# Gate, last linear layer and spread of a four-layer GNN in one stage instead of three

## The chip, the cores and the metric

The kernel runs on one core of one Trainium2 chip. The metric is the device time of a whole execution, in microseconds (us). TensorE is called PE here, VectorE DVE, ScalarE ACT, GpSimd POOL and SyncE SP. All numbers of the change's part of the program are read from one profiled execution of the kernel before.

## The reference, cut to what matters

Four graph layers over 1250 nodes with 1024 features follow each other, each with a residual. The change touches the end of the third (the gate) and the fourth:

```python
z = jnp.concatenate([u, x], axis=1) @ w_gate + b_gate     # third layer, after its relations
h = jnp.tanh(u) * z + x * (1.0 - z)
x = x + h                                                 # called x3 below
h = jnp.maximum(_layernorm(x, axis=-1), 0.0)              # fourth layer
h = jnp.einsum('nd,od->no', h, W) + b                     # "linear"; W is [out, in]
msg = norm[:, None] * h[col]                              # norm = dinv[row] * dinv[col]
out = jax.ops.segment_sum(msg, row, num_segments=num_nodes)   # "spread"
x = x + out
```

The half of z that comes from x is made earlier and lies in memory as `zx`. The spread is a product with a matrix of edge counts (1280 by 1280, in memory as `counts`), which earlier stages made.

## The kernel before, in words

Nodes are held in `X` as NT = 10 tiles (b = 0 to 9) of 128 rows; a feature row has KD = 8 blocks of 128. Products keep full precision by splitting an operand in two: `hi` is a rounded copy (an ACT copy into fp32r) and `lo` the remainder (a DVE subtraction), and a product is the sum of hi·hi, hi·lo and lo·hi. PE has eight banks `ps[0]` to `ps[7]` of 512 columns. Where a stationary operand must have features on its partitions, PE turns 128x128 blocks by a product with `ident` ("transposes"), four into one bank; ACT copies the bank to `hi` and DVE makes `lo` from bank and `hi`.

The order of each engine is written out by hand, engine by engine, in a `Block` for each stage; engines wait for one another by semaphores. Each stage is a `Phase`: at its end all engines meet in a barrier (line 66) and its semaphores are cleared. The three stages:

- `gate_phase`. SP loads the eight rows of gate weights (`w.load`, L211, four slots), then for each tile zx, h2 and x2 (L1933, two buffers). PE turns tile b+1 of `X` (L2006, banks 0 to 3, two tiles deep), then does tile b's 48 products (L2022, banks 4 to 7). ACT makes `hi` (L1951) and the tanh of the tile into `th` (L1954). DVE makes `lo` (L1967), adds zx to the product (L1987), mixes in four operations (L1992 to L1995) with x3 written back to `X`, and takes the layer norm's statistics (L167 to L169). At the end SP stores x3 (L1936).
- `linear_phase`. Starts with the norm's square root for all ten tiles (L172 to L181) and ACT's normalised tiles `l_h` (L189). SP loads all of W (L2047). PE turns two tiles of `l_h` (L110) and all 64 blocks of W as 16 groups of four (L2102, `g` 0 to 15), ACT copies them (L2060) and DVE subtracts (L2075). Only when all 16 groups are done PE starts the ten tiles' products (L143); it turns tile b+1 ahead of tile b. DVE adds the bias and scales by dinv into `X` (L2086, L2089).
- `spread_phase`. POOL loads `counts` in ten pieces of 640 KB (L2133), ACT and DVE split `X` into `y_hi` and `y_lo` (L2138, L2158). PE (L2173) first goes over k for the four output tiles 0 to 3 together, then takes tiles 4 to 9 one by one, 40 matmuls each. DVE scales and adds x3 (L2164), which SP loads back (L2146), and SP stores the result (L2151).

Of the kernel before, what the change touches and what calls it, by code (L numbers as in the profile page):

```python
# [80 lines left out]
class LayerNormRelu:  # L81
# [3 lines left out]
    def __init__(self, ctx, nc, tag, ps, deep=2):  # L85
# [7 lines left out]
        self.h = sb("h", [P, 2, D], F32)  # L93
        self.hi = sb("hi", [P, 2, KD, P], F32R)
        self.lo = sb("lo", [P, 2, KD, P], F32R)
# [55 lines left out]
class Norm:  # L151
# [26 lines left out]

    def scalar(self, act):
# [13 lines left out]
class Weights:  # L193


    def __init__(self, ctx, nc, tag, dram, width=D, slots=4):
# [3 lines left out]
        self.stage = ctx.enter_context(nc.sbuf_tensor(f"{tag}_stage", [P, slots, width], F32))  # L200
# [1706 lines left out]
def gate_phase(nc, a, t, cst, X, ps, st):  # L1907

    with Phase(nc) as ctx:
        def sb(name, shape, dt=F32):  # L1910
            return ctx.enter_context(nc.sbuf_tensor("z_" + name, shape, dt))

        def sem(name):
            return ctx.sem("z_" + name)

        w = Weights(ctx, nc, "zw", a["L2_gnn_w_gate"][0:D, :])
        hi, lo = sb("hi", [P, 2, KD, P], F32R), sb("lo", [P, 2, KD, P], F32R)
        th = sb("th", [P, 2, D])
        ins = {n: sb(n, [P, 2, D]) for n in ("zx", "h2", "x2")}
        arrived = [sem("in0"), sem("in1")]  # L1920
        s_turn, s_hi, s_lo, s_mm, s_th, s_z, s_x, s_out = (sem(n) for n in (
            "turned", "hi_out", "lo_out", "product_done", "tanh_ready", "z_ready", "x_ready", "x_out"))
        s_chain = sem("v_chain")
        block = ctx.enter_context(nc.Block())

        @block.sync
        def _(sp):
            w.load(sp)
            for b in range(NT):
                if b >= 2:  # L1930
                    sp.wait_ge(s_x, b - 1)
                for n in ins:
                    sp.dma_start(ins[n][:, b % 2, :], t[n][b * P:(b + 1) * P, :]).then_inc(arrived[b % 2], 16)  # L1933
            for b in range(NT):
                sp.wait_ge(s_x, b + 1)
                sp.dma_start(t["x3"][b * P:(b + 1) * P, :], X[:, b, :]).then_inc(s_out, 16)  # L1936
            sp.wait_ge(s_out, 16 * NT)

        @block.scalar
        def _(act):  # L1940
            for b in range(NT):
# [3 lines left out]
                for n in range(2):  # L1945
# [5 lines left out]
                    nc.scalar.activation(hi[:, b % 2, 4 * n:4 * n + 4, :].rearrange("p k n -> p (k n)"), ps[2 * (b % 2) + n][:, :], ACT.Copy).then_inc(s_hi, 1)  # L1951
                if b >= 2:
                    act.wait_ge(s_x, b - 1)
                nc.scalar.activation(th[:, b % 2, :], X[:, b, :], ACT.Tanh).then_inc(s_th, 1)  # L1954

        @block.vector
        def _(dve):
# [6 lines left out]
            def lows(b):  # L1964
                for n in range(2):
                    dve.wait_ge(s_hi, 2 * b + n + 1)
                    nc.vector.tensor_tensor(lo[:, b % 2, 4 * n:4 * n + 4, :].rearrange("p k n -> p (k n)"), ps[2 * (b % 2) + n][:, :],  # L1967
                                            hi[:, b % 2, 4 * n:4 * n + 4, :].rearrange("p k n -> p (k n)").bitcast(F32), ALU.subtract).then_inc(s_lo, 1)

            for b in range(NT + 1):  # L1970
# [3 lines left out]
                if b < NT:  # L1974
                    lows(b)
                if b == 0:
                    for k in range(2, KD):
                        w.part_lo(dve, k)
                if b >= 1:
                    c = b - 1  # L1980
                    u = c % 2
                    zx, h2, x2 = (ins[n][:, u, :] for n in ("zx", "h2", "x2"))
                    dve.wait_ge(arrived[u], 48 * (c // 2 + 1))
                    dve.wait_ge(s_mm, c + 1)
                    for n in range(2):
                        cut = slice(n * HALF, (n + 1) * HALF)
                        last = nc.vector.tensor_tensor(zx[:, cut], ps[4 + 2 * u + n][:, :], zx[:, cut], ALU.add)  # L1987
                    chain.up(last)
                    dve.wait_ge(s_chain, chain.n)
                    nc.vector.sem_inc(s_z, 1)  # L1990
                    dve.wait_ge(s_th, c + 1)
                    link(nc.vector.tensor_tensor(th[:, u, :], th[:, u, :], h2, ALU.subtract))  # L1992
                    link(nc.vector.tensor_tensor(th[:, u, :], th[:, u, :], zx, ALU.mult))
                    link(nc.vector.tensor_tensor(x2, x2, h2, ALU.add))
                    nc.vector.tensor_tensor(X[:, c, :], x2, th[:, u, :], ALU.add).then_inc(s_x, 1)  # L1995
                    dve.wait_ge(s_x, b)
                    st.tile(X, c, link)

        @block.tensor
        def _(pe):  # L2000
            def turn(b):
                for n in range(2):
                    if b >= 2:
                        pe.wait_ge(s_lo, 2 * (b - 2) + n + 1)
                    for k in range(4):
                        last = nc.tensor.transpose(ps[2 * (b % 2) + n][:, k * P:(k + 1) * P], X[:, b, (4 * n + k) * P:(4 * n + k + 1) * P], cst["ident"][:, :])  # L2006
                    last.then_inc(s_turn, 1)

            turn(0)
            for b in range(NT):  # L2010
# [4 lines left out]
                for k in range(KD):  # L2015
# [4 lines left out]
                    for x_, w_, f, e in ((hi, w.hi, k == 0, False), (hi, w.lo, False, False), (lo, w.hi, False, k == KD - 1)):  # L2020
                        for n in range(2):
                            last = nc.tensor.matmul(ps[4 + 2 * (b % 2) + n][:, :], x_[:, b % 2, k, :], w_[:, k, n * HALF:(n + 1) * HALF], start=f, stop=e)  # L2022
                last.then_inc(s_mm, 1)


def linear_phase(nc, a, t, cst, X, ps, st, dinv):

    with Phase(nc) as ctx:
        def sb(name, shape, dt=F32):
            return ctx.enter_context(nc.sbuf_tensor("l_" + name, shape, dt))  # L2030

        def sem(name):
            return ctx.sem("l_" + name)

        ln = LayerNormRelu(ctx, nc, "l3", ps)
        st.begin(ctx, "l3s")
        stage = sb("stage", [P, KD, D])
        w_hi, w_lo = sb("w_hi", [P, KD, D], F32R), sb("w_lo", [P, KD, D], F32R)
        bias = sb("bias", [P, D])
        s_in, s_bias = [sem(f"w_in{o}") for o in range(KD)], sem("bias_in")  # L2040
        s_turn, s_hi, s_lo, s_done, s_chain = sem("w_turned"), sem("w_hi_out"), sem("w_lo_out"), sem("read"), sem("v_chain")
        block = ctx.enter_context(nc.Block())

        @block.sync
        def _(sp):
            for o in range(KD):
                sp.dma_start(stage[:, o, :], a["L3_gnn_W"][o * P:(o + 1) * P, :]).then_inc(s_in[o], 16)  # L2047
            sp.dma_start(bias[:, :], row_broadcast(a["L3_gnn_b"], D)).then_inc(s_bias, 16)

        @block.scalar  # L2050
        def _(act):
            st.scalar(act)
            act_h(nc, act, ln, X, st, 0)
            act_h(nc, act, ln, X, st, 1)
            for g in range(2 * KD):
                o, n = g // 2, g % 2
                if g == 2:
                    ln.part_hi(act, 0)
                act.wait_ge(s_turn, g + 1)
# [241 lines left out]
```

## Time and profile before

| what | us |
|---|---|
| time, median of 3 runs (lowest, highest) | 2910.82 (2909.16, 2912.68) |
| the profiled execution's own time | 2918.1 |
| its span | 2916.3 |
| gate, first to last product | 2543.04 to 2660.8 |
| linear, first to last product | 2690.65 to 2806.8 |
| spread, first to last product | 2816.70 to 2910.55 |
| last DVE addition, then the last store and the end | 2910.65, 2916.3 |

The profiled execution took 7.3 us more than the median of the timed runs. Positions are microseconds from the start of its span. PE busy is the time in which a matmul record is open; the granted clock (PEclk) is a share of full speed, and its two levels are 0.50 (1.2 GHz) and 1.00 (2.4 GHz). A matmul of 128x512 starts every 0.227 us at the full clock and every 0.427 us at the half one, so two of them take 0.453 or 0.853.

### The profile page before, as it was taken

The numbers are of one execution on the slowest core, as the hardware profiler recorded it, in microseconds if no ns is written. First come the engines' busy times: TensorE is split into PE (matmuls) and PEld (weight loads), VectorE is DVE, ScalarE is ACT, GpSimd is POOL, SyncE is SP. The second block draws the span as 40 slices with busy tenths as digits, with TensorE's granted clock in tenths as the row PEclk, the third lists the DMA queues.
The fourth block names the chain that finished last, engine by engine and source line by source line (L and its number), as shares of the span: only waits on it lengthen the run. The fifth ranks groups of instructions, "written<-read, shape, count | busy, mean of one in ns | idle before, by whom it ended". The sixth has DMA issues, their size and how long they took to land. (4 is left out here: it accounts for less than half of the span.)

```text
span 2916.3 us, 36988 instructions
## 1 busy us (share of the span) xinstructions
PE 2449.7 (84%) x13188; PEld 1917.7 (66%) x13188; DVE 1664.1 (57%) x2450; ACT 998.2 (34%) x1937; POOL 1187.1 (41%) x1101
## 2 busy tenths in 40 slices
PE   2574666529699797899999999999999999897989
PEld 2563555414356476767888888888877777686877
DVE  7997999899622598342001144444446776676231
ACT  0332555334444432411112244333334444422110
POOL 0686777420371474000777434333326555300000
PEclk8687888759899899999999999999999999999999
DMA  3003555443444322442222455555546666545024
GB/s 101 1 28 96 147 148 148 70 119 104 138 123 138 97 60 80 145 153 76 92 76 91 134 170 170 169 169 167 169 142 181 180 201 186 182 159 192 1 105 128
DMA packets 203724, 367.23 MB, mean 126 GB/s; under 512 B 40347, under 2 KB 101522, under 8 KB 203414
## 3 DMA queue, kind: packets, MB, share of 16 engines
q1 hardware_dynamic: 147392, 223.46, 23.2%
q0 software_dynamic: 55072, 138.94, 18.0%
q10 hardware_dynamic: 1078, 2.47, 0.4%
q8 instruction: 106, 1.74, 0.3%
q14 instruction: 76, 0.62, 0.1%
HBM read 267.06 MB, written 96.18 MB: 125 GB/s over the span
## 5 line engine op out<-in xcount | busy, mean ns | idle before, releaser
L1886 PE MATMUL bank<-r_w_hi,r_hT_hi 128*128 128x512 f32 x1600 | 636.6, 398 | 10.9 <-DVE r_w_lo L1714 5.5
L1888 PE MATMUL bank<-r_w_hi,r_hT_lo 128*128 128x512 f32 x1600 | 627.9, 392 | 0.0
L1887 PE MATMUL bank<-r_w_lo,r_hT_hi 128*128 128x512 f32 x1600 | 627.6, 392 | 0.0
L1629 POOL DMA_INDIRECT r_got<-t_y,r_meta x392 | 400.5, 1022 | 486.4 <-PE bank L1856 335.5
L1758 DVE SCALAR_TENSOR_TENSOR r_got<-r_got,r_weigh,r_g_hi 128x512 fp32r<-128x512 f32 x392 | 277.8, 749 | 256.3 <-ACT r_g_hi L1664 255.6
L1886 PEld LDWEIGHTS bank<-r_w_hi,r_hT_hi 128*128 128x128 f32 x1600 | 303.1, 189 | 83.9 <-issue 12.5
L1888 PEld LDWEIGHTS bank<-r_w_hi,r_hT_lo 128*128 128x128 f32 x1600 | 302.7, 189 | 64.9
L1887 PEld LDWEIGHTS bank<-r_w_lo,r_hT_hi 128*128 128x128 f32 x1600 | 303.5, 190 | 60.3
L1714 DVE TENSOR_TENSOR r_w_lo<-r_stage,r_w_hi 128x512 fp32r<-128x512 f32 x160 | 108.3, 693 | 391.9 <-ACT r_w_hi L1647 391.4
L1283 POOL DMA_INDIRECT t_list<-rec,cell x160 | 215.2, 1345 | 285.9 <-issue 191.8
L1664 ACT ACTIVATE r_g_hi<-r_got,r_weigh 128x512 fp32r<-128x512 f32 x392 | 267.4, 719 | 186.6 <-DMA r_got<-t_y,r_meta 146.9
L1618 POOL DMA_INDIRECT r_weigh<-t_inv,r_meta x196 | 187.6, 957 | 301.8 <-DMA r_early<-in_L_gnn_b_gate_dram 239.6
L1653 ACT ACTIVATE r_y<-bank 128x512 f32<-128x512 f32 x160 | 95.4, 596 | 560.4 <-PE bank L1888 560.4
L763 POOL DMA_INDIRECT m_gl<-t_xl,lsrc x208 | 230.3, 1107 | 79.5 <-issue 63.1
L1855 PE MATMUL bank<-r_g_hi,r_one_hot 128*128 128x512 f32 x392 | 158.2, 403 | 19.9 <-DVE r_got L1758 19.5
L1856 PE MATMUL bank<-r_got,r_one_hot 128*128 128x512 f32 x392 | 153.5, 391 | 0.0
L1647 ACT ACTIVATE r_w_hi<-r_stage 128x512 fp32r<-128x512 f32 x160 | 100.8, 632 | 103.1 <-DMA r_stage<-in_L_gnn_weight_dram 54.6
L2133 POOL DMA_DIRECT2D f_c<-t_counts x10 | 5.4, 611 | 294.8 <-POOLq L66 294.8
L1081 PE MATMUL bank<-u_one_c,u_one_r 128*128 128x320 f16 x208 | 55.9, 363 | 79.2 <-DVE u_one_c L1003 61.5
L1855 PEld LDWEIGHTS bank<-r_g_hi,r_one_hot 128*128 128x128 f32 x392 | 73.7, 188 | 51.8 <-DVE r_got L1758 37.4
L343 POOL TENSOR_TENSOR e_put_src<-e_in_slot,e_src 128x512 f16<-128x512 f16 (+1 forms) x43 | 65.1, 1515 | 103.0 <-DVE e_in_slot L518 103.0
L1270 DVE CUSTOM_DVE_ANT_0 a_prod<-h,a_vec 128x1024 f32<-128x1024 f32 x20 | 24.5, 1226 | 139.7 <-ACT h L1260 139.4
(366 smaller groups left out, 4390.5 us busy)
## 6 DMA issues: line engine op xcount, KB each, us to landing
t_y<-r_y SPq DMA_DIRECT2D x160, 256.0 KB, 2.3
r_stage<-in_L_gnn_weight_dram SPq DMA_DIRECT2D x128, 256.0 KB
t_tiles<-u_pairs SPq DMA_DIRECT2D x52, 320.0 KB, 2.6
a_c_in<-t_tiles SPq DMA_DIRECT2D x128, 130.0 KB
m_xrq<-t_xr SPq DMA_DIRECT2D x208, 64.0 KB
t_x<-x SPq DMA_DIRECT2D x20, 512.0 KB, 5.9
t_counts<-a_c_out SPq DMA_DIRECT2D x64, 100.0 KB
q_p<-t_counts SPq DMA_DIRECT2D x10, 640.0 KB, 4.7
```

What stands on the lines that cost most here:

```text
L763: pool.indirect_dma_start(out=gl[:, n % NG, i, :], out_offset=None, in_=t["xl"][:, :], in_offset=bass.IndirectOffsetOnAxis(ap=lsrc[:, 4 * ...
L1283: pool.indirect_dma_start(out=t["list"][:, :], out_offset=bass.IndirectOffsetOnAxis(ap=keep["cell"][0:EP, c:c + 1], axis=0), in_=keep["rec ...
L1618: pool.indirect_dma_start(out=weigh[:, e:e + 1], out_offset=None, in_=t["inv"][:, :], in_offset=bass.IndirectOffsetOnAxis(ap=meta[:, e, 1: ...
L1629: pool.indirect_dma_start(out=got[:, slot, :].bitcast(F32), out_offset=None, in_=t[f"y{f}"][:, :], in_offset=bass.IndirectOffsetOnAxis(ap= ...
L1664: nc.scalar.activation(g_hi[:, (n * QT + j) % HB, :], got[:, slot, :].bitcast(F32), ACT.Copy, scale=weigh[:, e:e + 1]).then_inc(s_ghi, 1)
L1714: nc.vector.tensor_tensor(w_lo[:, n % KD, :], stage[:, n % WS, :], w_hi[:, n % KD, :].bitcast(F32), ALU.subtract).then_inc(s_wlo, 1)
L1758: nc.vector.scalar_tensor_tensor(out=got[:, slot, :], in0=got[:, slot, :].bitcast(F32), scalar=weigh[:, e:e + 1], in1=g_hi[:, (n * QT + j) ...
L1855: nc.tensor.matmul(ps[4 + n % 2][:, :], lhs, g_hi[:, (n * QT + j) % HB, :], start=(j == 0), stop=False)
L1856: last = nc.tensor.matmul(ps[4 + n % 2][:, :], lhs, got[:, (n % 2) * QT + j, :], start=False, stop=(j == QT - 1))
L1886: nc.tensor.matmul(ps[s % 4][:, :], hT_hi[:, k, rows], w_hi[:, k, :], start=(k == 0), stop=False)
L1887: nc.tensor.matmul(ps[s % 4][:, :], hT_hi[:, k, rows], w_lo[:, k, :], start=False, stop=False)
L1888: last = nc.tensor.matmul(ps[s % 4][:, :], hT_lo[:, k, rows], w_hi[:, k, :], start=False, stop=(k == KD - 1))
```

## The change

The three stages become one, `tail_phase`, with one barrier at its end. The order of work inside:

- Gate. PE turns the next tile into banks 0 and 1 alone, so it waits for `lo` of the tile before (`if b >= 1`). ACT's tanh and DVE's mix are done in place in `X`. In tiles 1 to 8 PE turns one group of W after the fourth of the eight k (`w_turn(b - 1)`), ACT and DVE split it into `wa_hi` and `wa_lo` (output columns 0 to 511) one tile later. SP loads W's rows into the gate weights' four stage slots as these come free. The norm's root and shift are made for tiles 0 to 7 (EARLY) before the last gate tile, for 8 and 9 (LATE) later. In the last tile PE turns the first two normalised tiles.
- Between gate and linear. Linear's tile 0 is done in two halves of 512 columns: the left one with `wa`, with the groups 8 to 15 of W turned between its steps; then the right one with `wb`, which lies where the gate's weights were. DVE does the last tile's mix in turns with the groups.
- Linear. DVE writes bias and dinv into a small buffer `v`; one tile later ACT writes `y_hi` (over `X`) and DVE `y_lo`.
- Spread. POOL loads pieces 0 and 1 of `counts` once x3 is done, and pieces 2 to 9 into the place of linear's weights when all of linear's products are done. PE begins with k = 0 and 1 for output tiles 0 and 1, then for 2 and 3, and goes on with k = 2.

Shapes, counts of products and matmuls, and the loop at the end over tiles 4 to 9 stay. The diff, cut:

```diff
-def gate_phase(nc, a, t, cst, X, ps, st):
+def tail_phase(nc, a, t, cst, X, x_at, ps, st, dinv, out):
...
+            if g < KD:
+                o, n, whi, wlo = g // 2, g % 2, wa_hi, wa_lo
+            else:
+                o, n, whi, wlo = 4 + g % 4, (g - KD) // 4, wb_hi, wb_lo
...
+        def w_bank(g):
+            return ps[2 + g % 2] if g < KD else ps[6 + g % 2]
...                                                       (SP)
+                if o < 4:
+                    sp.wait_ge(w.lo_out, 4 + o + 1)
+                else:
+                    sp.wait_ge(s_wturn, 2 * (o - 4) + 2)
+                sp.dma_start(stage[:, o % 4, :], a["L3_gnn_W"][o * P:(o + 1) * P, :]).then_inc(s_in[o], 16)
...
+                if b == 2:
+                    for o in range(4):
+                        l_row(o)
...                                                       (POOL)
+                if k == 0:
+                    pool.wait_ge(s_x, NT)
+                if k == 2:
+                    pool.wait_ge(ln.used, NT)
+                pool.dma_start(counts(k), t["counts"][k * P:(k + 1) * P, :]).then_inc(s_c[k], 16)
...                                                       (ACT, after the gate's tiles)
+            st.part_scalar(act, EARLY, 0)
+            act.wait_ge(st.s_ready, 1)
+            act_h(nc, act, ln, X, st, 0)
+            act_h(nc, act, ln, X, st, 1)
+            act.wait_ge(s_mm, NT - 1)
+            ln.part_hi(act, 0)
+            for g in range(KD, 2 * KD):
+                w_part(g)
...                                                       (DVE, after the gate's tiles)
+            ln.part_lo(dve, 0)
+            z(NT - 1)
+            for g in range(KD, 2 * KD):
+                w_part(g)
+                if (g - KD) % 2 == 0:
+                    mix(NT - 1, (g - KD) // 2)
...                                                       (PE)
-                    if b >= 2:
-                        pe.wait_ge(s_lo, 2 * (b - 2) + n + 1)
+                    if b >= 1:
+                        pe.wait_ge(s_lo, 2 * (b - 1) + n + 1)
...
+                pe.wait_ge(s_in[o], 16)
+                if g >= 2:
+                    pe.wait_ge(s_wlo, g - 1)
...
+                    if k == 3 and 1 <= b <= KD:
+                        w_turn(b - 1)
+                    if b == NT - 1 and k in (5, 6):
+                        pe.wait_ge(s_wlo, KD)
+                        ln.turn(pe, ident[:, :], k - 5)
...
+            pe.wait_ge(s_z, NT - 1)
+            for k in range(KD):
+                if k % 4 == 0:
+                    pe.wait_ge(ln.lo_ready, k // 4 + 1)
+                half_step(0, k, 0)
+                if k == 1:
+                    pe.wait_ge(s_z, NT)
+                if k >= 1:
+                    w_turn(KD + k - 1)
+            w_turn(2 * KD - 1)
+            for k in range(KD):
+                if k % 4 == 0:
+                    pe.wait_ge(s_wlo, KD + k + 4)
+                last = half_step(0, k, 1)
...
+            for first, ks in ((0, range(2)), (2, range(2)), (0, range(2, NT))):
+                for k in ks:
+                    pe.wait_ge(s_c[k], 16)
+                    pe.wait_ge(s_ylo, k + 1)
```

What PE has in a row at the end of the gate, before (L2022 gate products, L1909 and L2092 the ends and starts of stages, L110 and L2102 the turns of tiles and of W, L143 linear's products):

```order
L2022 MATMUL bank<-zw_lo,z_hi 128x512 x2
L2022 MATMUL bank<-zw_hi,z_lo 128x512 x2
L1909 UNCONDITIONAL_BRANCH
L2092 UNCONDITIONAL_BRANCH
L110 MATMUL bank<-ident,l_h 128x128 x16
L2102 MATMUL bank<-ident,l_stage 128x128 x64
L143 MATMUL bank<-l_w_hi,l_hi 128x512 x2
```

The same place in the changed kernel (L2238 gate products, L109 and L2209 the turns of tiles and of W, L2215 a half step of linear):

```order
L109 MATMUL bank<-ident,z_h 128x128 x8
L2238 MATMUL bank<-zw_hi,z_hi 128x512 x2
L2238 MATMUL bank<-zw_lo,z_hi 128x512 x2
L2238 MATMUL bank<-zw_hi,z_lo 128x512 x2
L2215 MATMUL bank<-z_wa_hi,z_hi 128x512
L2215 MATMUL bank<-z_wa_lo,z_hi 128x512
L2215 MATMUL bank<-z_wa_hi,z_lo 128x512
L2215 MATMUL bank<-z_wa_hi,z_hi 128x512
L2215 MATMUL bank<-z_wa_lo,z_hi 128x512
L2215 MATMUL bank<-z_wa_hi,z_lo 128x512
L2209 MATMUL bank<-ident,z_stage 128x128 x4
```

The turns of tiles moved ahead into the gate's last tile, and the block of 64 turns of W was cut into groups of four, of which eight stand in the gate and eight between linear's first half steps.

DVE at the same place, before (L1987 the last addition of zx, L1992 to L1995 its mix, L2075 the remainders of W):

```order
L1987 TENSOR_TENSOR z_zx<-bank,z_zx 128x512 x2
L1992 TENSOR_TENSOR z_th<-z_th,z_h 128x1024
L1993 TENSOR_TENSOR z_th<-z_th,z_zx 128x1024
L1994 TENSOR_TENSOR z_x<-z_x,z_h 128x1024
L1995 TENSOR_TENSOR x<-z_x,z_th 128x1024
L167 BN_STATS parts<-x 128x6
L168 BN_STATS parts<-x 128x6
L169 BN_AGGR mv<-parts 128x2
```

And in the changed kernel (L2100 the remainders of W; L2115, L2119, L2121 and L2126 the mix; L126 the remainder of a turned tile):

```order
L126 TENSOR_TENSOR z_lo<-bank,z_hi 128x512 x2
L2108 TENSOR_TENSOR z_zx<-bank,z_zx 128x512 x2
L2100 TENSOR_TENSOR z_wb_lo<-bank,z_wb_hi 128x4x128
L2115 TENSOR_TENSOR x<-x,z_h 128x1024
L2100 TENSOR_TENSOR z_wb_lo<-bank,z_wb_hi 128x4x128 x2
L2119 TENSOR_TENSOR x<-x,z_zx 128x1024
L2100 TENSOR_TENSOR z_wb_lo<-bank,z_wb_hi 128x4x128 x2
L2121 TENSOR_TENSOR z_x<-z_x,z_h 128x1024
L2100 TENSOR_TENSOR z_wb_lo<-bank,z_wb_hi 128x4x128 x2
L2126 TENSOR_TENSOR x<-z_x,x 128x1024
L2100 TENSOR_TENSOR z_wb_lo<-bank,z_wb_hi 128x4x128
```

The mix is spread over the groups of W, and the statistics of the last tile come behind them.

## Rows read from the trace of the kernel before

**Rows 1.** Chain that ended last, in order of time: start us, us, what

```profile
2810.55 6.10 DMA f_c<-t_counts
...
2816.70 93.86 PE bank L2173 x400
```

**Rows 2.** Busy time by stretch: us; PE, PEld, DVE, ACT, POOL; PEclk; DMA share; GB/s

```profile
2660.80:2690.65 29.85, 13.43 (x81) 10.98 (x80) 19.20 (x30) 15.00 (x24) 0.00 (x0) 0.77 0.52 200
2690.65:2806.80 116.15, 116.15 (x544) 96.68 (x544) 29.24 (x45) 17.66 (x26) 0.00 (x0) 1.00 0.00 1
2806.80:2816.70 9.90, 0.15 (x2) 0.00 (x1) 7.53 (x8) 6.57 (x7) 5.40 (x10) 0.62 0.59 209
2816.70:2823.30 6.60, 6.60 (x16) 5.17 (x17) 5.96 (x6) 3.00 (x4) 0.00 (x0) 0.54 1.10 417
2823.30:2910.55 87.25, 87.24 (x385) 71.89 (x383) 12.59 (x18) 0.00 (x0) 0.00 (x0) 1.00 0.41 135
```

**Rows 3.** Timeline of PE, gate's end to linear's second tile: start us, us, instruction

```profile
2660.32 0.61 PE L2022 MATMUL bank<-zw_hi,z_lo 128*128 128x512 f32 x2
...
2682.97 6.01 PE L2102 MATMUL bank<-ident,l_stage 128*128 128x128 f32 x40 [1.17 <-DVE l_w_lo L2075]
2690.65 0.73 PE L143 MATMUL bank<-l_w_hi,l_hi 128*128 128x512 f32 x2 [1.67 <-DVE l_w_lo L2075]
...
2701.67 1.03 PE L110 MATMUL bank<-ident,l_h 128*128 128x128 f32 x8
...
2713.45 1.03 PE L110 MATMUL bank<-ident,l_h 128*128 128x128 f32 x8
```

**Rows 4.** Timeline of PE, the gate's start

```profile
2543.04 1.19 PE L2022 MATMUL bank<-zw_hi,z_hi 128*128 128x512 f32 x2 [5.58 <-DVE z_lo L1967]
...
2554.21 0.68 PE L2022 MATMUL bank<-zw_hi,z_hi 128*128 128x512 f32 x2
```

**Rows 5.** Timeline of DVE in the gate: the first tiles

```profile
2552.88 1.23 DVE L219 TENSOR_TENSOR zw_lo<-zw_stage,zw_hi 128x1024 fp32r<-128x1024 f32 x1 [1.03 <-ACT zw_hi L215]
...
2558.24 1.29 DVE L1987 TENSOR_TENSOR z_zx<-bank,z_zx 128x512 f32<-128x512 f32 x2 [2.94 <-DMA z_x<-t_x]
2559.68 1.23 DVE L1992 TENSOR_TENSOR z_th<-z_th,z_h 128x1024 f32<-128x1024 f32 x1
2560.94 1.23 DVE L1993 TENSOR_TENSOR z_th<-z_th,z_zx 128x1024 f32<-128x1024 f32 x1
...
2566.29 1.29 DVE L1967 TENSOR_TENSOR z_lo<-bank,z_hi 128x512 fp32r<-128x512 f32 x2
...
2575.76 1.29 DVE L1967 TENSOR_TENSOR z_lo<-bank,z_hi 128x512 fp32r<-128x512 f32 x2
```

**Rows 6.** Splitting of W and of y: by line (busy us, mean ns) and timeline of DVE

```profile
L2060 ACT ACTIVATE l_w_hi<-bank 128x512 fp32r<-128x512 f32 x16 | 9.3, 608 | 4.1 <-PE bank L2102 4.1
...
2682.14 8.46 DVE L2075 TENSOR_TENSOR l_w_lo<-bank,l_w_hi 128x512 fp32r<-128x512 f32 x14
...
2811.22 11.44 DVE L2158 TENSOR_TENSOR f_y_lo<-x,f_y_hi 128x1024 fp32r<-128x1024 f32 x10 [2.15 <-ACT f_y_hi L2138]
```

**Rows 7.** Busy time by stretch, DMA around the gate's start (columns as in rows 2)

```profile
2555.00:2560.00 5.00, 5.00 (x28) 4.22 (x27) 1.92 (x4) 1.09 (x2) 0.00 (x0) 1.00 0.86 350
2560.00:2565.00 5.00, 5.00 (x24) 4.14 (x23) 4.86 (x5) 0.28 (x1) 0.00 (x0) 1.00 0.02 7
```

**Rows 8.** Timeline of PE before the gate, where its clock fell

```profile
2513.73 0.50 PE L1855 MATMUL bank<-r_g_hi,r_one_hot 128*128 128x512 f32 x1 [0.62 <-DVE r_got L1758]
...
2515.86 0.79 PE L1855 MATMUL bank<-r_g_hi,r_one_hot 128*128 128x512 f32 x1 [1.39 <-DVE r_got L1758]
...
2519.01 0.42 PE L1888 MATMUL bank<-r_w_hi,r_hT_lo 128*128 128x512 f32 x1
```

**Rows 9.** The counts' loads: their issue and time to landing, us min/median/max

```profile
L2133 POOL DMA_DIRECT2D f_c<-t_counts x10: 582/608/648, 2810.6 to 2815.3; - x10
...
DMA to landing us min/median/max: 6.1/7.4/8.6
```

More of the change, by code:

```diff
@@ new lines, in stats, with finish @@
+            def stats(c):
+                dve.wait_ge(s_x, c + 1)
+                st.tile(X, c, link)
+            def finish(c):
+                dve.wait_ge(ln.used, c + 1)
+                if c >= 2:
+                    dve.wait_ge(s_ylo, c - 1)
+                for n in range(2):
+                    cut = slice(n * HALF, (n + 1) * HALF)
+                    last = nc.vector.tensor_tensor(v[:, c % 2, cut], ps[4 + 2 * (c % 2) + n][:, :], bias[:, cut], ALU.add)
+                last.then_inc(s_done, 1)
+                dve.wait_ge(s_done, c + 1)
+                nc.vector.tensor_scalar(v[:, c % 2, :], v[:, c % 2, :], dinv[:, c:c + 1], None, ALU.mult).then_inc(s_v, 1)
@@ L1971, in _, with y_part @@
+            def y_part(c):
+                dve.wait_ge(s_yhi, c + 1)
+                nc.vector.tensor_tensor(y_lo[:, c, :], v[:, c % 2, :], y_hi[:, c, :].bitcast(F32), ALU.subtract).then_inc(s_ylo, 1)
+            for b in range(NT):
                 if b == 0:
@@ L1978, in _ @@
                         w.part_lo(dve, k)
+                if b >= 2:
+                    w_part(b - 2)
                 if b >= 1:
[L1980 to L1995, printed above, removed]
@@ L1996, in _ @@
-                    dve.wait_ge(s_x, b)
-                    st.tile(X, c, link)
+                    z(b - 1)
+                    for step in range(4):
+                        mix(b - 1, step)
+                    stats(b - 1)
+                if b == EARLY.stop:
+                    st.part_var(EARLY)
+                    st.part_vector(dve, EARLY, 0)
+            ln.part_lo(dve, 0)
[4 more added lines that the diff above has]
+                    mix(NT - 1, (g - KD) // 2)
@@ L2019, in _ @@
                         pe.wait_ge(s_lo, 2 * b + k // 4 + 1)
-                    for x_, w_, f, e in ((hi, w.hi, k == 0, False), (hi, w.lo, False, False), (lo, w.hi, False, k == KD - 1)):
+                    for x_, w_, first, end in ((hi, w.hi, k == 0, False), (hi, w.lo, False, False), (lo, w.hi, False, k == KD - 1)):
                         for n in range(2):
-                            last = nc.tensor.matmul(ps[4 + 2 * (b % 2) + n][:, :], x_[:, b % 2, k, :], w_[:, k, n * HALF:(n + 1) * HALF], start=f, stop=e)
@@ L2108, in _ @@
+            w_turn(2 * KD - 1)
[3 more added lines that the diff above has]
+                last = half_step(0, k, 1)
+            last.then_inc(ln.used, 1)
+            for b in range(1, NT):
+                if b + 1 < NT:
+                    ln.turn(pe, ident[:, :], b + 1)
                 if b >= 2:
                     pe.wait_ge(s_done, b - 1)
-                ln.product(pe, b, w_hi, w_lo, [ps[4 + 2 * (b % 2)], ps[5 + 2 * (b % 2)]])
@@ new lines, in _ @@
+                for k in range(KD):
+                    if k % 4 == 0:
+                        pe.wait_ge(ln.lo_ready, 2 * b + k // 4 + 1)
+                    half_step(b, k, 0)
+                    last = half_step(b, k, 1)
+                last.then_inc(ln.used, 1)
+            for first, ks in ((0, range(2)), (2, range(2)), (0, range(2, NT))):
+                for k in ks:
+                    pe.wait_ge(s_c[k], 16)
+                    pe.wait_ge(s_ylo, k + 1)
+                    for b in range(first, 4 if k >= 2 else first + 2):
+                        if b >= 2 and k == 0:
+                            pe.wait_ge(s_done, NT - 3 + b)
+                        spread(b, k)
@@ L2185, in _ @@
                 for k in range(NT):
-                    step(b, k)
+                    spread(b, k)
 def constants(nc, cst, t):
```

320 lines of the change are left out of this document (165 added, 155 removed).

## The prediction

> **What bounds the kernel now.** I read the chain of waits first [rows 1]: the last 94 us are PE's 400 matmuls of the spread, and ahead of them stands a load of `counts` for which everybody waits, itself started after a barrier. Then the table by stretches [rows 2]: inside linear and inside the spread PE is busy without a gap at the full clock, so no other engine matters there. What is left are the seams. From the gate's last product to linear's first there are 29.85 us with 13.43 of PE work, and between linear and spread 9.90 us with almost none; the 6.60 us behind that run at a mean clock of 0.54. The last view is PE's timeline at those seams [rows 3], and DVE's in the gate [rows 5], since DVE gets the new work. So a change here is worth what it takes out of PE's idle time, less what it adds to PE's own line.
>
> **The first seam.** Before, from the end of the gate's last matmuls (2660.32 + 0.453 = 2660.77) to the place where linear's tile 0 is done and the next turn starts (2701.67) it is 40.9 us [rows 3]. It holds the last addition, mix and statistics, a barrier, the norm, 16 turns of tiles, 64 of W with their splitting, and 48 products (24 pairs of 0.453, 10.9 us).
>
> After, PE has in this stretch the 48 products (10.9) and eight groups of four turns. What a turn costs: a gate or linear tile with eight turns takes 11.78 us (2701.67 to 2713.45) and has 10.88 of products, so eight turns are 0.90 and four 0.45 to 0.5 [rows 3]; eight groups are 3.8. PE alone would need 14.7. But the groups pass through ACT and DVE with two banks, so I walk through it, from the last gate product as 0. DVE's addition starts 0.3 later and takes 1.4, ready at 1.75; PE has two half steps of linear (2 x 3 x 0.227 = 1.36) to cover it and stalls 0.4. Group 8 is turned by 2.25; ACT's copy takes 0.61 [rows 6] and, with a quarter of a microsecond for each hand-over (my allowance; the 0.3 from the last product to DVE is of that size), its remainder is made by 3.85. From there DVE is the chain: seven more remainders at 8.46 / 14 = 0.60 [rows 6] and four mix operations at 1.26 (2559.68 to 2560.94, [rows 5]) are 9.3, so DVE ends at about 13.3. Group 15 may be turned when group 13's remainder is there, at 13.3 less one remainder (15), one mix and one more remainder (14), or 10.85; its turn ends at 11.3. The right half's first four steps need no later group and last 2.7, to 14.0, so the last remainder at 13.3 hides. The tile is done at 11.3 + 5.44 = 16.8. The seam costs 16.8 instead of 40.9: **-24.1**. Bounds: PE alone, 14.7, is the floor. The upper one has each of the eight groups go round PE, ACT and DVE in turn with two in flight; with 0.45 + 0.25 + 0.6 + 0.7, or 2.0, per group and a mix operation of 1.26 in every second one, it is 8 x 1.0 + 5.0 + 2.0 = 15 for the last remainder and 20 for the tile.
>
> **What goes into the gate.** Eight groups of W's turns, 8 x 0.48: **+3.8**, and the turns of linear's first two tiles, 16 transposes: **+1.8**; both are on PE's path because the gate is PE without gaps. DVE's cover: before, its round per tile is 9.47 us (2566.29 to 2575.76, [rows 5]) in PE's 11.78; with one remainder more, 0.6 to 0.7, it is 10.1 in PE's 12.25. The new wait (PE turns tile b+1 only when tile b's remainder is out) has 12.25 - 0.2 - 9.3 = about 2.7 us to spare in a steady tile: the addition starts 0.2 to 0.3 behind the product, the rest of the round follows, and the remainder of the next tile closes it at 9.5. In the eighth tile DVE also waits for ACT's square root of the norm; I have no row that gives this wait alone and take it to fit into the 2.7, once. I price both at 0; if the cover is gone the excess stands on PE once for each tile.
>
> The gate's start is another matter. The turns of tile 1 stood in PE's wait before the first product (5.58 us, [rows 4]); now they wait for tile 0's remainder, which ended that wait. Four of the eight come behind its second half: PE's first product starts 1.2 us later. The last gate weight's remainder lands at 2554.1 [rows 5] and its products started at 2554.21 [rows 4], so part of a faster start would be lost anyway; and PE is at the half clock there, which the earlier turns may shorten. **+0.8**, between 0 (the start is bound by the weights) and 2.0 (a full set of eight turns at the half clock behind the remainder, twice the 1.2 less what is hidden).
>
> Loads of W: four rows of 512 KB go in behind the first six tile loads. DMA moved 350 GB/s to 2560 and then lay idle [rows 7], so row 0 lands 1.5 us behind, at about 2561.5. PE asks for it in tile 1 after the turns and four of eight steps: 2556.5 + 0.9 + 5.4 = 2562.8. Priced at 0 with 1.3 us to spare, and at most some 4 us if all four rows share the engines. The tile loads of b = 2 come 2 MB later, some 6 us at that rate, when DMA was idle before.
>
> **Linear's tiles 1 to 9.** Same matmuls, same turns, PE at 1.00 without gaps [rows 2]. DVE had 29.2 us of work in 116 and gets ten remainders of `y` at 11.44 / 10 = 1.14 [rows 6]; ACT, with 17.7 of work, gets ten copies of the same tiles: hidden. **0**. If x3's stores ran late, `y_hi` and then `y_lo` would be late, but they have more than a tile (11.8) in hand.
>
> **The second seam.** Before: from 2806.79 to 2816.70 PE has nothing, 9.9 us; then, within 6.60 us, seven pairs run at the half clock (0.853 instead of 0.453 each at a mean clock of 0.54, [rows 2]), 7 x 0.40 = 2.8. Both go if PE finds work at once: **-12.7**. It has pieces 0 and 1 for four output tiles, 8 steps of four matmuls, 7.25 us. The pieces from 2 on are asked for only when the last product is done. Before, the first piece landed 6.10 us behind the end of its issue [rows 1], which takes about 0.6, and the records of the pieces have 6.1 to 8.6 [rows 9]. So piece 2 is there at 6.8 and PE is at it at 7.25; 0.45 is left. From then on a step over k takes PE 3.63 us, and 640 KB at 417 GB/s [rows 2] 1.57, so only the first can be late. I add **+0.2**, between 0 and 2.0 (0.55 + 8.6 - 7.25 = 1.9).
>
> The Trainium skill (DMA: Bandwidth & Descriptors, Anatomy of one DMA — SWDGE (gpsimd) path) gives a fixed cost of about 2.0 us and the bytes over 436 GB/s for a load by this path; an estimate by that page is 3.5 us for a piece. The trace does not agree for pieces in a burst (6.1 at least), and the sum uses the rows; by the page the 0.2 would be 0.
>
> The spread's remaining matmuls and the end stay: the loads of x3 and the stores have the same order, and PE's tiles 4 to 9 wait for additions that were long done. **0**.
>
> **The sum.** -24.1 + 3.8 + 1.8 + 0.8 - 12.7 + 0.2 = -30.2 us. The profiled execution would go from 2918.1 to 2887.9, its span from 2916.3 to 2886.1; I carry the same difference to the median of the runs, which is 7.3 below the profiled one: 2910.8 - 30.2 = **2880.6**.
>
> **The rivals.**
> - *The first seam stays bound by the chain of the three engines, and PE's clock falls in it.* For it: PE waits there in several short pieces, and once before two such waits, 0.62 and 1.39 us within three, were followed by seven matmuls at the half clock [rows 8]. Against it: a wait of 1.17 amid the turns of W kept the clock at 1.00 behind it, the first product at 2690.65 ran full [rows 3], and my waits sum to 2 in 11. Price: seam at its upper bound (+3.2) and seven to fourteen matmuls at +0.2 (+2): 2885.8. The Trainium skill (TensorE: Matmul & The Clock Gate, A second HAM failure mode: psum-queue depth-cycling) warns of this mechanism: groups of matmuls that cycle through banks leave small idle pieces, and the clock swings between its two levels. In this trace it happened at 2516 and not at 2683.
> - *Loads are late.* W's row 0 holds PE in the gate by up to 4, or piece 2 holds it by 1.9, or both by less: 2884.
> - *Better than walked through.* The first seam at PE's floor, and the start for nothing: 2880.6 - 2.1 - 0.8 = 2877.7.
> - *Slower than before: DVE becomes the gate's bound.* All of tile b+1 now hangs on DVE's round, since the banks are single. The forecast is used up when the round exceeds PE's 12.25 by 30.2 / 8 = 3.8 us, at 16.0 in place of 10.1; it would need each in-place operation or the strided write to run at twice its time. At 17.0 it gives 2910.8 + 8 = 2919. Nothing in the rows speaks for it; the same shapes have the same times everywhere.
> - *The change does not do what it says:* the counts' or weights' places overlap something that is still read, so that a wait serialises again. All waits in the order are as described; if the second seam stayed in full, 2893.
>
> **How the numbers follow.** Forecast 0.58 (own range 2878 to 2883), first seam and clock 0.17, late loads 0.10, better 0.09, second seam stays 0.03, slower 0.03. Leaving out both ends, the range is 2876 to 2887. About 0.2% (5.8 us) is what a measurement can tell from no change; all cases but the last are beyond it: faster 0.96, same 0.01, slower 0.03.
>
> **What would show it.** In the changed profile: no idle time of PE over 2 us from the gate's first product to the last of the spread; the gate's products over 123.4 us in place of 117.8 (+3.8 and +1.8); 16.8 us from the gate's last product to the end of linear's first tile, with DVE busy in it throughout; a gap of under 1 us before k = 2 of the spread, and no matmul of the spread at the half clock. The prediction is wrong if PE waits for `lo` at each turn of a gate tile, if W's row 0 or piece 2 is waited for by more than 2 us, or if the seam's clock is under 1.00.

## The result and the profile after

| | before | after |
|---|---|---|
| median of the runs (lowest to highest), us | 2910.3 (2909.2 to 2912.7), 4 runs | 2885.3 (2881.7 to 2892.0), 4 runs |
| ratio, 95% interval | | 0.9911 (0.9897 to 0.9926) |
| profiled execution, its span | 2918.1, 2916.3 | 2887.4, 2885.6 |

The change is 25.0 us faster, and the interval makes that 21.5 to 30 us. Four more runs of the changed kernel, taken later with eleven of the kernel before, gave 2886.9 against 2914.2: -27.4 us, ratio 0.9910 (0.9896 to 0.9924).

The profiled spans differ by 30.7 us, but 3.0 of these lie ahead of the changed stage, where the code is the same: the last product before it starts at 2530.41 in the one and at 2527.39 in the other. (Over the fourteen profiles of this document that product starts anywhere from 2522.1 to 2534.9, so a span alone can't judge this change.) So from here on I count from that product to the spread's last: 379.7 us before and 351.8 after in the first two profiles, 27.9 less.

The chain that ended last, in the changed kernel (start us, us, what; L2238 is the gate's product, L2215 linear's, L2221 the spread's), at the seams:

```profile
2663.14 0.87 PE bank L109 x8
2664.02 1.39 PE bank L2238 x6
2665.50 1.30 DVE z_zx L2108 x2
2668.86 1.13 DVE x L2115
2673.86 1.13 DVE z_x L2121
2676.37 5.47 PE bank L2215 x24
2681.84 0.87 PE bank L109 x8
...
2765.17 21.79 PE bank L2215 x96
2786.95 92.67 PE bank L2221 x400
```

Before, this chain ended in a load and 94 us of PE [rows 1]; now it is PE from the gate to the end, with DVE (6.2 us in seven pieces) and ACT (1.2) in turns with PE over the first 10.5 us of the seam. The busy time by stretch (columns as in [rows 2]):

```profile
2541.92:2665.23 123.31, 123.31 (x594) 102.44 (x593) 92.64 (x118) 33.26 (x47) 0.00 (x0) 0.99 0.56 205
2665.23:2681.68 16.45, 15.16 (x82) 11.90 (x81) 13.66 (x20) 8.02 (x12) 1.17 (x2) 1.00 0.33 105
2681.68:2786.79 105.11, 105.11 (x497) 87.80 (x496) 37.26 (x53) 25.14 (x32) 0.00 (x0) 1.00 0.07 25
2786.79:2794.00 7.21, 7.21 (x33) 5.86 (x32) 4.39 (x5) 1.06 (x1) 4.59 (x8) 1.00 0.81 271
```

The first row is the gate, the second the first seam with all of linear's tile 0, the third tiles 1 to 9, the fourth the spread's first 7.2 us. PEclk is 1.00 in the last three; the 9.9 idle and 6.6 slow microseconds of [rows 2] have no counterpart.

PE at the first seam (the rows that wait or turn, against [rows 3]):

```profile
2665.23 0.39 PE L2215 MATMUL bank<-z_wa_hi,z_hi 128*128 128x512 f32 x1
...
2666.84 0.66 PE L2209 MATMUL bank<-ident,z_stage 128*128 128x128 f32 x4
...
2670.74 0.63 PE L2209 MATMUL bank<-ident,z_stage 128*128 128x128 f32 x4 [0.28 <-DVE z_wb_lo L2100]
...
2675.74 0.63 PE L2209 MATMUL bank<-ident,z_stage 128*128 128x128 f32 x4 [0.92 <-DVE z_wb_lo L2100]
2676.12 0.47 PE L2215 MATMUL bank<-z_wb_hi,z_hi 128*128 128x512 f32 x1
...
2681.68 1.03 PE L109 MATMUL bank<-ident,z_h 128*128 128x128 f32 x8
```

Linear's first half step follows the gate's last product at once, and PE waits three times: a quarter of a microsecond for the last addition (2666.59 to 2666.84), 0.28 before group 11 and 0.92 before group 15. Linear's tile 0 is done at 2681.68, 16.45 after the gate's last product.

The gate's start (PE and, below it, what DVE waited for), against [rows 4] and [rows 5]:

```profile
2540.30 1.97 PE L2200 MATMUL bank<-ident,x 128*128 128x128 f32 x8 [6.45 <-DVE z_lo L2095]
2541.92 1.20 PE L2238 MATMUL bank<-zw_hi,z_hi 128*128 128x512 f32 x2
```
```profile
2554.79 1.29 DVE L2108 TENSOR_TENSOR z_zx<-bank,z_zx 128x512 f32<-128x512 f32 x2 [0.85 <-DMA z_x<-t_x]
...
2566.87 1.29 DVE L2108 TENSOR_TENSOR z_zx<-bank,z_zx 128x512 f32<-128x512 f32 x2 [2.45 <-PE bank L2238]
```

The eight turns of tile 1 now stand between the wait and the first product, 1.6 us at the half clock. In the steady gate DVE still waits 2.45 to 2.65 us per tile for PE, so it is not the bound.

No step of mine had the next thing. The spread's matmuls:

```profile
2850.26 0.63 PE L2221 MATMUL bank<-z_y_lo,z_wb_hi 128*128 128x512 f32 x2
2850.73 0.62 PE L2221 MATMUL bank<-z_y_hi,z_wb_hi 128*128 128x512 f32 x2
```

Rows of two matmuls lie 0.47 us apart and not 0.453: 92.67 us for 400 is 0.2317 each, at a granted clock of 1.00. Before, a matmul of the warm spread took 0.2267, as in the gate and in linear. Over 400 that is 2.0 us.

### The profile page after: what moved, and what is told of

Read it like the earlier page. It is cut to its first block and busy times, and to the rows that moved or that the text cites. A ratio compares the mean times of both kernels' runs of the same rounds, so it can differ in the third digit from the quotient of the medians.

```text
span 2885.6 us, 36960 instructions
## 1 busy us (share of the span) xinstructions
PE 2443.8 (85%) x13188; PEld 1909.9 (66%) x13188; DVE 1661.4 (58%) x2453; ACT 999.9 (35%) x1938; POOL 1192.7 (41%) x1101
## 5 line engine op out<-in xcount | busy, mean ns | idle before, releaser
L800 ACT ACTIVATE m_pm<-bank,m_run 128x128 f32<-128x128 f32 x208 | 59.3, 368 | 124.7 <-DVE m_run L849 124.7
```

## The experiments

All stretches are read from the profiles of one execution each. "Stage" is the time from the last product before the gate to the spread's last. The same code does not take the same time in every profile. In five profiles of the kernel before (it and the variants with only the spread's buffers moved) the gate has 130.1 to 131.8 us from the last product ahead of it to its own last, the first seam (gate's last product to the end of linear's tile 0) 40.2 to 41.0 and the pause before the spread 9.2 to 11.9. The changed kernel's seam is steadier, 16.44 to 16.46 in five. The kernel before, run in turns with the variants, had medians of 2909.4 us (13 runs, beside the late counts, the late mix, the own banks and y_lo over X), 2913.0 (7, beside W's groups behind the gate, the 640 and the 128 bytes and the two edits of order) and 2914.2 (11, beside the rest).

**The second seam.** The counts' first two pieces are asked for only when linear is done, as all ten were before:

```diff
                 if k == 0:
                     pool.wait_ge(s_x, NT)
-                if k == 2:
                     pool.wait_ge(ln.used, NT)
```

> The changed kernel with all ten pieces of counts asked for only when the last product of linear is done. Theory (the second seam was worth its idle time and the half clock behind it): PE waits about 6.8 us for piece 0 between linear and spread and then runs some six to eight pairs at the half clock (2.4 to 3.2 us), so the stage from linear's last product to the spread's last is 9.2 to 10 us longer than in the changed kernel. Rival (the counts were hidden anyway, PE stays warm): under 2 us. Second question, on the spread's matmuls, which start every 0.2317 us in the changed kernel and every 0.2267 in the kernel before: if that is a state of PE's queue that a start without a pause leaves behind, they go back to 0.2267 behind the pause and the spread is 1.9 us shorter; if it comes from where the operands lie, they stay at 0.2317.

PE (L2220 is the spread there):

```profile
2788.89 1.22 PE L2220 MATMUL bank<-z_y_hi,z_c 128*128 128x512 f32 x2 [4.87 <-DMA z_c<-t_counts]
2789.91 1.05 PE L2220 MATMUL bank<-z_y_lo,z_c 128*128 128x512 f32 x2
```

The wait is 4.87 us and eleven matmuls run at the half clock, 2.2 us. From linear's last product to the spread's last it is 99.9 us against 92.7 (stage 358.3 against 351.8). So the seam gives 7.2 us back when the load is late, and less than the 9.2 to 10 that I expected: the piece came 5 us and not 6.8 after linear's last product. In the kernel before the same stretch took 103.6 us. The other 3.7 us hang on what this run leaves out too, the barrier and the work around it, less the slow matmuls; no run takes them apart. Runs: 2890.8 (two). The second question is answered too: behind the pause the spread's matmuls keep 0.2317. In this run's gate, which the edit doesn't touch, PE also waited for the first row of W:

```profile
2557.79 0.65 PE L2208 MATMUL bank<-ident,z_stage 128*128 128x128 f32 x4 [0.44 <-DMA z_stage<-in_L_gnn_W_dram]
```

**The first seam: who holds PE.** The mix behind the eight remainders:

```diff
             for g in range(KD, 2 * KD):
                 w_part(g)
-                if (g - KD) % 2 == 0:
-                    mix(NT - 1, (g - KD) // 2)
+            for step in range(4):
+                mix(NT - 1, step)
```

> The changed kernel with DVE's four mix operations of the last gate tile behind all eight remainders of W instead of between them. Theory (DVE's chain of remainders and mix holds PE in the first seam by the difference of 16.45 and the 14.7 of PE's own work): the waits before groups 11 and 15 (0.28 and 0.92 us) go, the seam from the gate's last product to the end of linear's tile 0 falls from 16.45 to about 15.2, the whole by 1.2. Rival (the chain through the two banks and ACT sets the pace, not DVE): the seam stays within 0.3 us of 16.45. Neither expects x3's later stores to matter.

The seam falls to 15.37 us. The wait before group 11 is gone and that before group 15 falls from 0.92 to 0.38. Between its remainders DVE now waits 0.31 to 0.45 us for ACT's copy, so what is left of that wait is the rival's chain, from PE through ACT and DVE with two banks. But tile 1's remainder now comes behind the mix, and PE waits for it:

```profile
2676.63 0.63 PE L2209 MATMUL bank<-ident,z_stage 128*128 128x128 f32 x4 [0.38 <-DVE z_wb_lo L2100]
...
2684.13 0.50 PE L2215 MATMUL bank<-z_wa_hi,z_hi 128*128 128x512 f32 x1 [0.53 <-DVE z_lo L126]
```

Linear's tiles 1 to 9 take 105.9 in place of 105.1. DVE's chain did hold PE, by 1.1 us in the seam, and its order matters on both sides of the seam. Runs: 2883.9 (four, 2872.9 to 2889.1), which can't tell 0.3 us.

**The gate's start.**

```diff
-                    if b >= 1:
-                        pe.wait_ge(s_lo, 2 * (b - 1) + n + 1)
+                    if b >= 2:
+                        pe.wait_ge(s_lo, 2 * (b - 1 - (b == 2)) + n + 1)
...
-                        last = nc.tensor.transpose(ps[n][:, ...
+                        last = nc.tensor.transpose(ps[n + 2 * (b == 1)][:, ...
```

> The changed kernel, but tile 1 of the gate is turned into banks 2 and 3, at once behind tile 0, without waiting for tile 0's remainder. Theory (the single pair of banks put eight turns behind the wait at the gate's start): the first gate product starts 1.2 us earlier, relative to the end of DVE's remainder, and the gate ends 0.4 to 1.2 earlier, less if the gate weights' loads or a later rise of the clock take it back. Rival (the start is bound by the gate weights and by the clock): the first product is earlier and the first tile ends at the same time, gain under 0.3.

From the last product before the gate the first gate product comes at 12.25 us (14.53 in the changed kernel's profile). Over all profiles it is 12.3 to 12.8 in three with two pairs of banks and 13.7 to 14.5 in five with one, so 1.6 us earlier in the mean. But six rows at the half clock follow it where the changed kernel had three, and the gate ends at 136.4 against 137.6. With all profiles: 136.4, 136.5 and 136.6 with two pairs of banks, 136.8 to 137.6 (five, mean 137.15) with one. Worth 0.7 us; the earlier start is mostly given back to the clock. Runs: 2884.4 (two).

**W's groups behind the gate instead of in it** (in one block ahead of linear's first half step; loads and splits moved with them, no barrier):

```diff
-                    if k == 3 and 1 <= b <= KD:
-                        w_turn(b - 1)
...
-            pe.wait_ge(s_z, NT - 1)
+            pe.wait_ge(s_z, NT)
+            for g in range(KD):
+                w_turn(g)
+            pe.wait_ge(s_wlo, KD)
```

> The changed kernel without W's groups in the gate: all sixteen groups behind its last product, eight of them as a block before linear's first half step, the other eight as before; no barrier. Theory (turning W inside the gate saves the wait for ACT and DVE, not PE's own work): the gate's products take 3.8 us less (119.3), and the seam grows by eight groups at the pace of two banks through three engines, 0.9 to 1.1 us each plus 1.5 for the last one's way: to 25 to 27 us, the whole 4.5 to 6 slower than the changed kernel. Rival (the groups would be just as hidden there, the gain is all from the missing barrier): the seam grows by no more than the 3.8 us taken from the gate, no change.

From its first product to its last the gate has 118.4 us, against 122.5 to 123.4 with the groups in it, and the seam has 29.8 against 16.45. The whole stage takes 360.3, 8.5 to 9.3 more than in the changed kernel's two profiles. The run also splits the gain at the first seam: with the eight groups as a block but without the barrier the seam is already 10.9 us shorter than before (40.7), and placing the groups takes off the other 13.4, of which the gate pays 4 to 5. What the barrier alone costs, apart from the norm and from the 16 turns of tiles that left the seam, no run shows. The block is dearer than forecast because of the clock (L2205 turns, L2211 is linear):

```profile
2658.79 1.23 PE L2205 MATMUL bank<-ident,z_stage 128*128 128x128 f32 x8 [1.07 <-DVE z_wa_lo L2098]
2660.92 1.94 PE L2205 MATMUL bank<-ident,z_stage 128*128 128x128 f32 x8 [0.91 <-DVE z_wa_lo L2098]
...
2666.86 0.80 PE L2211 MATMUL bank<-z_wa_hi,z_hi 128*128 128x512 f32 x1 [1.41 <-DVE z_wa_lo L2098]
```
```profile
2655.20:2660.90 5.70, 2.32 (x16) 1.71 (x17) 3.40 (x6) 2.28 (x4) 0.00 (x0) 0.99 0.29 93
2660.90:2666.90 6.00, 3.92 (x17) 3.03 (x17) 3.23 (x5) 2.39 (x4) 0.00 (x0) 0.50 0.58 188
```

After 5.7 us in which PE was busy for 2.32, the granted clock fell to its lower level, the same eight turns took 1.94 instead of 1.23 us and linear's first seven matmuls ran at 0.427. In the changed kernel the waits are shorter, stand between products, and the clock stays at 1.00. This is my first rival's mechanism. The Trainium skill (TensorE: Matmul & The Clock Gate, A second HAM failure mode: psum-queue depth-cycling) describes it for a bf16 kernel, as small idle pieces between groups of matmuls that cycle through banks: the trace agrees for this run and not for the changed kernel. Runs: 2889.2 (two).

**The slow matmuls.** In the kernel before, the counts and both halves of y start at byte 60576, 111776 and 152736 of a partition, all with remainder 1184 by 2048. In the changed one y_lo (167072) and the counts have 1184 and y_hi, over X at 18208, has 1824, which is 640 more. A matmul's own operands lie at multiples of 512 bytes behind these starts. First the kernel before with y_lo at X's place:

```diff
-        y_hi, y_lo = sb("y_hi", [P, NT, D], F32R), sb("y_lo", [P, NT, D], F32R)
+        y_hi, _ = sb("y_hi", [P, NT, D], F32R), sb("y_gap", [P, NT, D], F32R)
+        y_lo = nc.alloc_sbuf_tensor_at("f_y_lo", [P, NT, D], F32R, offset=x_at)
```

> The kernel before, with one edit: y_lo is written over X, where the changed kernel has y_hi, instead of behind y_hi. The time of the stages stays. Question: the spread's matmuls. If the place of the moving operand makes them start every 0.2317 us, this shows in the 200 matmuls with y_lo or in all 400 (+1 to +2 us in the spread); if not, they stay at 0.2267.

All warm matmuls of the spread, with y_hi as well as with y_lo, take 0.2317 us:

```profile
2850.19 0.62 PE L2174 MATMUL bank<-f_y_lo,f_c 128*128 128x512 f32 x2
2850.66 0.62 PE L2174 MATMUL bank<-f_y_hi,f_c 128*128 128x512 f32 x2
```

So the change's 2.0 us come with the place and not with the order. Runs: 2912.9 (eight) against 2909.4, ratio 1.0009 (0.9993 to 1.0025), which don't show it. Then the changed kernel with its buffers moved, X in its place:

```diff
         st.begin(ctx, "l3s")
+        sb("ahead", [P, 160])
         stage = sb("stage", [P, 4, D])
```

> The changed kernel with 640 unused bytes per partition ahead of the stage's own buffers, so that y_lo, the counts and y_hi (over X, which does not move) all start at the same remainder by 2048. In the changed kernel y_hi starts at 18208 (remainder 1824) and y_lo and the counts at 1184; in the kernel before all three have 1184. Theory (what slows the spread's matmuls is that operands which take turns start at different remainders): 0.2267 us again, the spread 1.9 us shorter, the whole 1.9. Rival (the place of X itself, or its distance of over 90 KB from the other half of y, does it): 0.2317 as before, no change.

The chain has

```profile
2794.12 90.68 PE bank L2222 x400
```

for the spread, 0.2267 each: 1.99 us for 640 unused bytes. It is the start and not the distance, which changed by those 640 bytes alone. Stage 349.5. Runs: 2885.6 (four, 2878.8 to 2892.5), which don't show it. And the kernel before with bytes put between the counts and both halves of y, so that only the moving operand and the stationary one differ:

```diff
         c = sb("c", [P, NT, NP], F32R)
+        sb("gap", [P, 32])
```

> The kernel before with 128 unused bytes per partition between the counts and y_hi: y_hi and y_lo have one remainder, the counts another. If the remainder of the moving against the stationary operand matters, the spread's matmuls start every 0.2317 us; if only y_hi against y_lo matters, or the distance, they stay at 0.2267. Nothing else changes.

> The kernel before with 256 unused bytes per partition between the counts and y_hi (128 gave 0.2324 us a matmul in the spread, 0 gives 0.2267). If the two operands must agree in their remainder by 512 or more, 0.232 again; if agreement by 256 is enough, 0.2267.

> The same with 512 bytes. If agreement of the remainders by 512 is enough, 0.2267 us a matmul; if it must be by 1024 or more, 0.232.

With 128 bytes all take 0.2324 (means over 385 matmuls; pairs 0.465 apart), with 256 and with 512 they take 0.2268. A pair at 128 and at 256 bytes:

```profile
2849.97 0.62 PE L2174 MATMUL bank<-f_y_hi,f_c 128*128 128x512 f32 x2
2850.43 0.64 PE L2174 MATMUL bank<-f_y_lo,f_c 128*128 128x512 f32 x2
```
```profile
2850.22 0.62 PE L2174 MATMUL bank<-f_y_hi,f_c 128*128 128x512 f32 x2
2850.67 0.61 PE L2174 MATMUL bank<-f_y_lo,f_c 128*128 128x512 f32 x2
```

Agreement of the two starts by 256 is enough. The 640 bytes of the changed kernel are 128 by that measure. Each of the three was run once (2922.7, 2913.2 and 2912.0 us), so only the profiles speak here.

**Together.** First the two edits of order, with tile 1's remainder ahead of the mix:

```diff
             for g in range(KD, 2 * KD):
                 w_part(g)
-                if (g - KD) % 2 == 0:
-                    mix(NT - 1, (g - KD) // 2)
             ln.part_lo(dve, 1)
+            for step in range(4):
+                mix(NT - 1, step)
```

> The changed kernel with the last mix behind the eight remainders and behind the remainder of linear's tile 1, and with tile 1 of the gate turned into banks 2 and 3. Theory: the seam takes 15.4 us as in the run with the mix last (15.37), and the 0.53 us for which PE waited there at linear's tile 1 go; with 0.5 to 1.2 from the gate's start the stage is 1.5 to 2.2 us shorter than the changed kernel's. Rival: the mix, ending later, delays x3's last store and the bias behind it, and DVE is late with later tiles: linear's tiles take over 105.3 us.

Seam 15.38, linear's other tiles 105.1, the wait for tile 1's remainder is gone; stage 349.6 against 351.8. Runs: 2885.4 (four). Then all three, and the changed kernel again beside it:

> The changed kernel with all that paid by itself: 640 bytes of padding ahead of the stage's buffers, the last mix behind the eight remainders and behind the remainder of linear's tile 1, and tile 1 of the gate turned into banks 2 and 3. Theory (the three are at different places and add up): from the last product before the gate to the spread's last it takes 347.6 us (349.6 with the last two alone, less 2.0 for the spread), against 351.8 in the changed kernel's profile; the whole is 3.5 to 4 us faster than the changed kernel in the same rounds. Rival (what is gained is given back at the next wait): 349.5 or more, under 2 us.

> The changed kernel itself again, for a comparison in the same rounds on the same chip: the forecast's theory has it 27 to 29 us under the kernel before; its first four runs had 25.

Stage 347.7 (347.6 expected) against 351.0: 3.3 us, as the parts add up (1.1 in the seam, 0.2 to 0.7 in the gate, 2.0 in the spread). The chain of the one with all three and its seam:

```profile
2780.86 90.68 PE bank L2222 x400
```
```profile
2660.00:2676.00 16.00, 15.54 (x86) 12.61 (x86) 10.09 (x14) 8.03 (x12) 0.00 (x0) 1.00 0.15 61
```

Its median is 2882.4 (2879.3 to 2895.4, six runs) against 2886.9 (2885.6 to 2889.5, four), 4.5 us less where 3.5 to 4 were expected, but the intervals of the two ratios, 0.9888 to 0.9925 and 0.9896 to 0.9924, overlap. The gain is shown in the profile by stretch and not by the runs.

## Why the prediction was right, point by point

Stretches in us. In the first three rows "before" is the mean of five profiles, of it and of the variants with only the spread's buffers moved; in the last two it is its own profile alone, because the variants change the spread. "After" is the mean of the changed kernel's own two profiles.

| step | forecast | measured |
|---|---|---|
| gate, from the last product ahead of it to its own last | +3.8 +1.8 +0.8 = +6.4 | 130.8 to 137.2: +6.4 |
| first seam to the end of linear's tile 0 | -24.1 (to 16.8) | 40.7 to 16.45: -24.3 |
| linear, tiles 1 to 9 | 0 | 105.12 to 105.12: 0 |
| pause before the spread | -9.9 +0.2 | 10.14 to 0.23: -9.9 |
| the spread | -2.8 | 93.45 to 92.43: -1.0 |
| sum | -30.2 | -28.8 |

- **First seam.** The walk through it was right to 0.35 us in its length, and in its cause: the run with the mix moved shows that DVE's chain held PE by 1.1 us. Of the waits, I had the one for the last addition (0.4, measured 0.25) and the one before group 15 (its turn begins 10.5 us into the seam, forecast 10.85), but not the 0.28 before group 11. DVE was not busy throughout, as my sign for it said, but for 13.66 of 16.45 us. The upper bound (20) wasn't needed.
- **Into the gate.** The sum is right, within the 1.7 us by which the gate before differs from profile to profile. Of its parts, the groups are a little dearer (a tile takes 12.28 us and not 11.78, so eight cost 4.0 and not 3.8), and the start is the most uncertain: 0.7 for the banks by the runs with own banks, against 0.8. DVE's cover held, with 2.45 to 2.65 us to spare where I had 2.7. The root of the norm cost nothing: DVE waited 0.94 us for it and then still 1.21 for PE.
- **Loads.** Priced at 0 and 0.2, and in the changed kernel's two profiles no load held PE. But W's row 0 was closer than I had it: it landed 0.79 and 0.27 us before PE turned it in the changed kernel's two profiles, and in the late run PE waited 0.44 us for it. So the second rival's mechanism exists, at under half a microsecond. Piece 2 of the counts, on the other hand, was there 4.85 us after linear's last product and PE came to it at 7.4, so 2.6 us were left where I had 0.45, and my 0.2 was too much. I had misread two rows there: the 6.10 us of [rows 1] run from the start of the issue and not from its end, and the 6.1 to 8.6 of [rows 9] are pieces 0 and 1 alone, since the trace before has no landing for the others. In the changed kernel piece 2 lands 4.4 us after its issue began; the others of its burst follow about 1.6 us apart, the last with 11.5. The late run's ten pieces have 4.3 to 13.8. The Trainium skill's figure (DMA: Bandwidth & Descriptors, Anatomy of one DMA — SWDGE (gpsimd) path), an estimate of 3.5 us, is too low for each of them.
- **Second seam.** The pause went as forecast. The half clock behind it was worth 3.0 us (93.45 from the first start to the last, less 399 steps of 0.2267) where I had 2.8; the row of the spread shows only -1.0 because the next point took 2.0 back.
- **What failed** is a step that I priced at nothing without an argument: "the spread's remaining matmuls ... stay". Their number and order stayed, but `y_hi` moved over X, to a start that differs from the counts' by 128 bytes modulo 256, and each matmul took 5 ns more, +2.0 us where the sum had 0. It is shown twice: the same displacement makes the kernel before slow, and its removal makes the changed kernel fast.
- **Rivals.** The clock did not fall in the seam; it does when W's groups stand in one block. W's first row was late by 0.44 us in one profile of five with this gate. DVE as the gate's bound was ruled out by its waiting for PE in each tile. The medians (2885.3 and 2886.9) lie nearer to the prices of the first two rivals (2885.8 and 2884) than to the forecast of 2880.6, and outside its own range; it is the stretches of the stage that decide for the forecast's mechanism. That the profiled execution came out at 2887.4 with 2887.9 forecast is luck: 3.0 us of its gain lie ahead of the stage.
- **What stays open.** From -28.8 in the stage to -25.0 and -27.4 in the medians there is a rest. Earlier stages, which the change doesn't touch, differ by up to 12.8 us from profile to profile (2522.1 to 2534.9), more than this rest; but the runs without a profile can't be split by stages, so where it lies is not shown.

## What to carry to other kernels

What there was to gain at the seams was PE's idle time and the half clock behind it; price such a merge by walking through each seam engine by engine, with the order of every queue, since the engine that becomes the seam's bound (DVE here) is not the one that bounds the stages. Work with waits in it (turn, copy, subtract through two banks) is cheap between long products and dear in a block of its own, by the waits and by the clock: 8.5 us or more for the same eight groups. When a buffer moves, compare the starts of the operands that TensorE reads together.

## What the runs showed of the hardware that I had not expected

A fp32r matmul of 128x512, each with its own weight load, starts every 0.2267 us at the full clock when the starts of its moving and of its stationary operands agree modulo 256 bytes (differences of multiples of 2048, and of these with 256 or 512 more, were run), and every 0.2317 to 0.2324 when they differ by 128 modulo 256 (differences of 128 and 640), 2.2 to 2.5%. In the 640 case only half of the matmuls read the displaced operand, and all of them were slower. Why is open: that the weight load of the next matmul and the stream of this one read the memory at the same time would fit, but no run tests it. Differences under 128 were not run.
